# Front re-planned, rotor angles on GpSimd, row 1's up half on VectorE, and idle matmuls ahead of row 0's transposed maxima

**Profiler page.** How to read it: one execution, slowest core, us unless ns; L and a number is a source line. 1 busy time by engine, 2 the same in 40 slices (tenths; PEclk the granted TensorE clock), 3 DMA queues, 4 the chain that set the end, 5 groups by cost and what they waited for, 6 DMA issues and landing times.

```text
span 209.7 us, 2924 instructions; the slowest of 8 cores (204.2 to 209.7 us)
## 1 busy us (share of the span) xinstructions
PE 185.9 (89%) x970; PEld 141.5 (67%) x970; DVE 149.0 (71%) x283; ACT 121.6 (58%) x208; POOL 83.1 (40%) x81
## 2 busy tenths in 40 slices
PE   6388999989988999999999999897989977999592
PEld 6266964854446457897876878686877855887480
DVE  4449367668873598469782429869999999997231
ACT  1213495068215797999998999996553553410031
POOL 5516800000011000566225581424779959684100
PEclk9855555589975799999999999999999999999757
DMA  5712433369940000000000000000000000000000
GB/s 115 177 12 41 100 102 101 101 177 289 278 179 0 3 0 0 3 0 0 2 0 3 0 3 0 0 3 0 0 0 0 2 0 3 0 0 0 3 25 25
DMA packets 12042, 9.15 MB, mean 44 GB/s; under 512 B 1214, under 2 KB 11004, under 8 KB 12028
## 3 DMA queue, kind: packets, MB, share of 16 engines
q1 hardware_dynamic: 11072, 8.73, 15.1%
q10 hardware_dynamic: 700, 0.21, 0.9%
q0 software_dynamic: 256, 0.04, 0.2%
HBM read 6.35 MB, written 0.26 MB: 32 GB/s over the span
## 4 chain that ended last, share of the span: by engine, by line
PE 48%; DVE 13%; ACT 13%; issue 11%; POOL 9%; DMA 4%; ACTq 1%; POOLq 0%; DVEq 0%
PE ring L854 8%; POOL prod L491 4%; DMA x<-in_L_attn_rel_emb_dram 4%; PE ring L758 3%; PE ring L714 3%; PE ring L810 3%; PE pa L870 3%; PE side L810 2%; ACT gsc L1337 2%; PE pa L771 2%; DVE prod L1982 2%; PE side L582 2%; ACT gsc L1343 2%; PE pb L771 2%; POOL prod L483 2%
## 5 line engine op out<-in xcount | busy, mean ns | idle before, releaser
L854 PE MATMUL ring<-ht,wgu 128*128 128x256 f32 x128 | 31.0, 386 | 0.8 <-DVE upc L1922 0.5
L854 PEld LDWEIGHTS ring<-ht,wgu 128*128 128x128 f32 x128 | 24.2, 196 | 4.7 <-issue 2.2
L916 PE MATMUL pb<-prod,wo 128*128 128x256 f32 x96 | 23.6, 382 | 0.9 <-POOL prod L491 0.8
L466 POOL TENSOR_TENSOR x<-xt,ya 128x256 f32<-128x256 f32 x2 | 1.5, 726 | 51.7 <-ACT ya L1307 51.7
L916 PEld LDWEIGHTS pb<-prod,wo 128*128 128x128 f32 x96 | 17.9, 190 | 4.5 <-POOL prod L491 1.7
L483 POOL TENSOR_TENSOR prod<-o_raw,rotors 128x512 f32<-128x512 f32 x12 | 15.5, 1304 | 4.8 <-PE pb L916 4.4
L474 POOL TENSOR_TENSOR gsc<-gsc,rows 128x512 f32<-128x512 f32 x8 | 11.5, 1444 | 14.9 <-ACT gsc L1343 14.9
L491 POOL TENSOR_TENSOR prod<-prod,rotors 128x512 f32<-128x512 f32 x12 | 15.2, 1275 | 4.1 <-DVE prod L1982 4.1
L447 POOL TENSOR_TENSOR rstd<-veps,mhalf 128x2 f32<-128x2 f32 x8 | 6.8, 845 | 25.4 <-DVE veps L1793 17.6
L870 PE MATMUL pa<-upc,wdown 128*128 128x256 f32 x64 | 16.0, 382 | 0.0
L1287 ACT ACTIVATE prob<-ring 128x1024 f32<-128x1024 f32 x12 | 12.0, 1025 | 3.9 <-PE ring L758 3.3
(11 more groups left out here) (323 smaller groups left out, 431.7 us busy)
## 6 DMA issues: line engine op xcount, KB each, us to landing
wgu<-_L_ffn_gate_up_proj_dram SPq DMA_DIRECT2D x1, 2048.0 KB, 11.2
rows<-qk_part SPq DMA_DIRECT2D x18, 64.0 KB
sc_all<-qk_part SPq DMA_DIRECT2D x16, 64.0 KB
wo<-in_L_attn_Wo_dram SPq DMA_DIRECT2D x1, 512.0 KB, 12.9
wk<-in_L_attn_Wk_dram SPq DMA_DIRECT2D x1, 512.0 KB, 7.1
wv<-in_L_attn_Wv_dram SPq DMA_DIRECT2D x1, 512.0 KB, 6.2
upc<-in_L_wmod_dram SPq DMA_DIRECT2D x1, 384.0 KB, 5.8
x_in<-in_L_attn_x_dram SPq DMA_DIRECT2D x2, 128.0 KB, 3.1
```

The lines of the kernel that those rows point to most:

```text
L854: last = mm(ring[:, n % 2, g * 512 + j * L:g * 512 + (j + 1) * L], lhsT=wgu[:, 2 * n + j, g:2 * D:2], rhs=ht[:, b, :], start=True, stop=Tr ...
L916: last = mm(pb[:, 0:L], lhsT=wo[:, (n - 1) // 2, 2 * c + j, :], rhs=prods[(b * CC + c) % 3][:, n - 1, j * L:(j + 1) * L], start=(c == 0 an ...
```

**Timings so far.**

| what | before |
|---|---|
| median of 3 runs | 213.53 us (211.55 to 214.06) |
| profiled execution: its own time | 211.69 us |
| its span, slowest core (core 2) | 209.7 us (cores 204.2 to 209.7) |
| PE, DVE, ACT, POOL busy in the span | 89%, 71%, 58%, 40% |
| granted TensorE clock, 20 to 40 us | 0.50 |
| granted TensorE clock, 100 to 180 us | 1.00 |
| angle passes on DVE (L1731, L1737, L1742), 84 to 95 us | 4.7 + 1.4 + 2.3 us |
| POOL busy, 30 to 60 us | 0.00 us |
| gate and up matmuls, first at | 81.3 us |

**Task.**

```python
# layer 0, attention: 16 heads of 8 columns, per row of the batch
q, k, v = split(h @ Wqkv + bqkv)
scores = (q @ k.T + pad(q @ rel_emb.T)) / sqrt(8)
x = x + ga * (softmax(scores) @ v @ Wout + bout)
# layer 0, experts
w = softmax over the top 4 of (h @ router_w + router_b)
gate = minimum(gu[..., ::2], 7.0);  up = clip(gu[..., 1::2], -7.0, 7.0)
act = (up + 1.0) * gate * sigmoid(1.702 * gate)
x = x + gb * sum_e w_e * (act_e @ down_e + bias_e)
# layer 1, attention: 16 heads of 64 columns, t = position
rotors = exp(1j * t * freqs);  k = exp(1j * 10 * (h @ Wk))
mem = cumsum(v * rotors), out_pos = real(mem * conj(rotors)) / sqrt(t)   # and the same with the shifted k
x = x + ga * ((out_pos * g0 + out_assoc * g1) @ Wo)
# layer 1, feed-forward: r = sigmoid(xr @ W_r.T), out = r * (relu(xk @ W_k.T)^2 @ W_v.T)
```

**Change tried.**

- Front: row 0's first parts of q and k are written from PSUM (`part_q` on ScalarE, and a VectorE operation), its second parts by VectorE (`second_part`). The rows tile has its axes exchanged, so that one transfer can carry q and k together (`copy_both`): row 0 then has 6 main and 9 rest transfers where it had 8 and 10. The relative embedding is one transfer on the sync queue where it was two on ScalarE's; small loads go from GpSimd's queue to ScalarE's and the sync queue. `heads_hot` is made once, in four pieces, and copied to row 1 by a transfer. The modulations and other small matmuls stand elsewhere in TensorE's order.
- `warm` ahead of `turn_max(0)`: before, nine idle matmuls stood directly ahead of it. Now eight do, followed by the twelve modulation passes of layer 1.
- Rotor angles: two scaled subtractions and a clip move from VectorE to GpSimd, the absolute value to ScalarE.
- Experts of row 1: `up` and `clip_up` of ScalarE go, and row 1 uses `up_first` and `last_first` of VectorE as row 0 does.
- The orders of all engines behind the front are rearranged as well, and 17 idle matmuls stand in the tail where 9 stood.

```diff
+        def copy_row(eng, b, n, m, r, step, end, done):
+
+            rows = (q_rows[b], k_rows[b])[n]
+            eng.dma_start(rows[r:end:step, :, :], qk_part[:, b, m, n, :]).then_inc(SET[done + str(b)], 16)
+
+        def copy_both(eng, b, m, r, step, end, done):
+
+            both = (rows_0, rows_1)[b]
+            eng.dma_start(both[r:end:step, :, :, :].rearrange("p h n t -> p h (n t)"), qk_part[:, b, m, :, :].rearrange("p n t -> p (n t)")).then_inc(SET[done + str(b)], 16)
+
...
             def spread(b):
 
                 need(sp, "part0", b, 1)
-                for n, m, r in ((0, 0, 0), (1, 0, 0), (0, 0, 1), (1, 0, 2)):
-                    main_row(sp, b, n, m, r)
-                need(sp, "part1", b, 1)
-                for n, m, r in ((1, 1, 1), (0, 1, 2)) + ((0, 1, 3), (1, 1, 3)) * b:
-                    main_row(sp, b, n, m, r)
+                if b == 0:
+                    main_row(sp, 0, 0, 0, 1)
+                    sp.wait_ge(*upto("k0"))
+                    main_both(sp, 0, 0, 0)
+                else:
+                    main_row(sp, 1, 0, 0, 1)
+                    main_row(sp, 1, 1, 0, 2)
+                    main_both(sp, 1, 0, 0)
+                second_ready(sp, b)
+                main_both(sp, b, 1, 3)
+                main_row(sp, b, 0, 1, 2)
+                if b == 1:
+                    main_row(sp, 1, 1, 1, 1)
...
+            load(rel_in[:, :, :], rel_emb[0:NT * P, :].rearrange("(p n) d -> p n d", n=NT), "ld_rel")
...
+            sp.wait_ge(*upto("hot_3"))
+            sp.dma_start(k_rows[1][0:HR, :, :], k_rows[0][0:HR, :, :]).then_inc(SET["rest1"], 16)
...
             def rest(b):
 
                 need(pool, "part0", b, 1)
+                need(pool, "q_sb", b, 1)
+                need(pool, "k_sb", b, 1)
                 need(pool, "part2", b, 0)
-                need(pool, "part1", b, 0)
                 pool.tensor_tensor(qk_rest[:, :, :], qk[:, b, :, :], qk_part[:, b, 0, :, :], ALU.subtract).then_inc(S["rest0"], 1)
 
             def rest_2(b):
 
-                need(pool, "part1", b, 1)
+                second_ready(pool, b)
                 need(pool, "rest0", b, 1)
                 pool.tensor_tensor(qk_part[:, b, 2, :, :], qk_rest[:, :, :], qk_part[:, b, 1, :, :], ALU.subtract).then_inc(S["part2"], 1)
+
+            def turns_off(c):
+
+                pool.wait_ge(*upto("whole" if c == 1 else "ang_1"))
+                if c == 1:
+                    pool.wait_ge(*upto("m2_ps"))
+                pool.tensor_scalar(off, whole, -(C1, C2)[c - 1], None, ALU.mult).then_inc(*mark("off_%d" % c))
+
+            def angles(c):
+
+                pool.wait_ge(*upto("off_%d" % c))
+                pool.tensor_tensor(ang, ang, off, ALU.add).then_inc(*mark("ang_%d" % c))
+
+            def angles_clip():
+
+                pool.wait_ge(*upto("ang_2"))
+                pool.tensor_scalar(ang, ang, PI_IN, -PI_IN, ALU.min, ALU.max).then_inc(*mark("ang"))
 
             def residual1(b):
...
             inverse_columns()
+            value_slots()
             iotas()
             deviation(0, "1")
-            load_small()
             deviation(1, "1")
             rest(0)
-            load_rest()
             rest_2(0)
             rest(1)
+            kept()
             rest_2(1)
+            turns_off(1)
+            angles(1)
+            turns_off(2)
             residual1(0)
             deviation(0, "2")
+            angles(2)
+            angles_clip()
             residual1(1)
...
 
-            warm(11, ring[:, 0, 0:512])
+            warm(8, ring[:, 0, 0:512])
+            head_1(0)
             turn_conditions()
-            head_1(0)
+            modulations(0, 0, 2, "m0_ps")
+            head_3(0)
             turn_rel()
             turn_qk_bias()
-            modulations(0, 0, 2, "m0_ps")
-            head_3(0)
             head_5(0)
+            head_1(1)
+            warm(1, ring[:, 0, 0:512])
+            head_3(1)
             head_6(0)
-            head_1(1)
             warm(3, ring[:, 0, 0:512])
-            head_3(1)
             head_5(1)
             turn_columns()
-            modulations(0, 2, 6, "m1_ps")
-            head_6(1)
-            modulations(1, 0, 6, "m2_ps")
             first_scores(0)
             first_scores(1)
-            turn_bias()
+            head_6(1)
+            warm(1, side[:, 0:512])
             first_scores(2)
-            turn_ffn()
-            turn_inv()
             first_scores(3)
             first_scores(4)
-            warm(1, side[:, 512:1024])
+            modulations(0, 2, 6, "m1_ps")
             first_scores(5)
             first_scores(6)
             first_scores(7)
-            warm(9, side[:, 512:1024])
+            warm(8, pb[:, :])
+            modulations(1, 0, 6, "m2_ps")
             turn_max(0)
-            warm(2, ring[:, 0, 512:1024])
+            turn_bias()
+            turn_ffn()
...
+            def part_q():
+
+                need(act, "qk_ps", 0, 1)
+                act.wait_ge(*upto("bcol"))
+                af(qk_part[:, 0, 0, 0, :], head_bank[0][:, 0:L], ACT.Identity, scale=float(DH) ** -0.5,
+                   bias=bq[:, 0:1]).then_inc(S["part0"], 1)
...
-            def up(b, n):
-
-                need(act, "gu_ps", b, n + 1)
-                need(act, "dn", b, n - NU + 1)
-                for j in range(2):
-                    af(upc[:, n % NU, j * L:(j + 1) * L], ring[:, n % 2, 512 + j * L:512 + (j + 1) * L], ACT.Relu, scale=-1.0,
-                       bias=gub_t[:, 1, 2 * n + j:2 * n + j + 1]).then_inc(S["upr" + str(b)], 1)
-
-            def clip_up(b, n):
-
-                ups_read(act, b, n)
-                af(upc[:, n % NU, :], upc[:, n % NU, :], ACT.Relu, scale=-1.0, bias=up_top[:, 0:1]).then_inc(S["upc"], 1)
-
...
-            def heads_hot(b):
+            def heads_hot(n):
 
                 dve.wait_ge(*upto("slot_of"))
-                nc.vector.tensor_copy(k_rows[b][0:HR, :, :], slot_of[0:HR, :].rearrange("p (h a) -> p h a", a=1)
-                                      .to_broadcast([HR, H, L])).then_inc(*mark("hot_" + str(b)))
+                nc.vector.tensor_copy(k_rows[0][0:HR, 4 * n:4 * n + 4, :], slot_of[0:HR, 4 * n:4 * n + 4]
+                                      .rearrange("p (h a) -> p h a", a=1).to_broadcast([HR, 4, L])).then_inc(*mark("hot_%d" % n))
...
+                if b == 0:
+                    tt(qk_part[:, 0, 0, 1, :], key_bank[0], relb[:, :], ALU.add).then_inc(*mark("k0"))
+                tt(qk[:, b, 1, :], key_bank[b], relb[:, :], ALU.add).then_inc(S["k_sb"], 1)
+                if b == 0:
+                    need(dve, "part0", 0, 1)
                 ts(qk[:, b, 0, :], head_bank[b][:, 0:L], bcol[:, 0:1], float(DH) ** -0.5, ALU.add, ALU.mult).then_inc(S["q_sb"], 1)
-                tt(qk[:, b, 1, :], head_bank[b][:, L:2 * L], relb[:, :], ALU.add).then_inc(S["k_sb"], 1)
+
+            def second_part():
+
+                need(dve, "part0", 0, 1)
+                dve.wait_ge(*upto("k0"))
+                need(dve, "q_sb", 0, 1)
+                need(dve, "k_sb", 0, 1)
+                tt(qk_part[:, 0, 1, :, :], qk[:, 0, :, :], qk_part[:, 0, 0, :, :], ALU.subtract).then_inc(*mark("p1"))
 
...
-            mean_weights()
             columns_of_time()
-            zero_rel()
             slots()
             stats(0)
             moments(0)
-            value_slots()
             conditions()
+            conditions_t()
             qk_weights()
             rel_columns()
+            normal(0)
             qk_bias_rows()
-            conditions_t()
+            first_modulation()
+            stats(1)
+            gate_rows()
+            moments(1)
+            heads_hot(0)
+            qk_bias()
+            rel_bias()
+            normal(1)
+            heads_hot(1)
+            head_5(0)
+            second_part()
+            row_of_time()
             small_constants()
-            stats(1)
-            normal(0)
-            qk_bias()
-            first_modulation()
-            rel_bias()
-            moments(1)
-            row_of_time()
-            head_5(0)
-            normal(1)
-            kept()
             head_6(0)
-            gate_rows()
-            heads_hot(0)
             head_5(1)
-            head_6(1)
-            small_tables()
+            heads_hot(2)
             columns()
             maxima(0)
             maxima(1)
@@ -2075,151 +2089,155 @@
             maxima(6)
             maxima(7)
             split_max(0)
+            heads_hot(3)
+            small_tables()
+            rows_of_max(0)
+            mix_weights()
+            modulations()
             weights()
-            mix_weights()
-            rows_of_max(0)
-            modulations()
+            head_6(1)
+            bias_of_out()
+            inverse_roots()
+            mean_weights()
             maxima_1(0)
             maxima_1(1)
-            heads_hot(1)
             maxima_1(2)
             maxima_1(3)
             maxima_1(4)
```

(200 more changed lines are left out.)

404 lines of the change are left out of this document (173 added, 231 removed).

**Effect.** Run time went up by 7.7%.

| what | before | after |
|---|---|---|
| median | 213.19 us (4 runs) | 229.88 us (4 runs, 228.78 at the lowest) |
| ratio | | 1.077, 95% interval 1.065 to 1.089 |
| span of the slowest core in the profiled execution | 209.7 us | 228.3 us |
| row 0's transposed maxima leave PSUM (ScalarE to `m_sb`) | 42.1 us | 37.0 us |
| row 1's transposed maxima leave PSUM | 63.5 us | 72.5 us |

In some runs of these kernels a few cores are granted a clock of 0.72 to 0.80 and the time is 10 us or more longer (247.91 us in one of the four after, 231.07 in one of before's 19 in a later series), and the ratios, unlike the medians, leave such runs out.

What follows compares the result with a forecast made beforehand. It took a chain of small steps, with TensorE at half speed, to bound the kernel until about 43 us, and ScalarE (98% busy) the experts. 213.5 - 5 (front) - 3.5 (up half) = 205.0 us, range 199.5 to 211.0.

Steps and rivals of the forecast that it cites:

- GpSimd is idle from 30 to 60 us and can hold the angles: Behind the front: GpSimd has free time there for the rotor angle passes moved off VectorE; no cost was counted.
- The front's gain: Up to row 0's transposed maxima: first scores start 6 to 8 us sooner, less added idle work; 5 us net.
- the idle matmuls' cost: Ahead of row 0's maxima transposes: eight idle matmuls and twelve modulation passes lose some 4.6 us where 2.4 were lost.
- half speed until about 43 us: In the front: TensorE is granted half speed while the kernel waits on a chain of small steps.
- The up half's gain: Experts: moving row 1's up half takes 12.1 us off ScalarE, of which TensorE lets 3 to 4 through; 3.5 counted.
- relief for VectorE: Experts: VectorE, 66% busy, loses the angle passes (8.4 us) while gaining row 1's up operations and a dearer product.
- The strongest way to slower: Up operations delay VectorE's memory work 10 us, idle passes cost 4, merged-transfer waits lose the front's gain: 219 us.
- the chance of slower: Whole kernel: slower by over 2% was given 0.08, within 2% 0.20, faster by over 2% 0.72.

**Why the prediction was wrong.**

It forecast 205.0 us; 229.9 us were measured. Point by point:

- **The step that failed: "GpSimd is idle from 30 to 60 us and can hold the angles."** That GpSimd had nothing to do there was true, and it finished three of the passes by 55.2 us. But the five passes, each one instruction over 2048 columns (5.38, 4.50 and 5.36 us for the first three), hold VectorE off, a cost that the prediction put at nothing. Between 39.9 and 55.2 us five small VectorE operations took 3.48, 1.70, 4.26, 5.13 and 1.82 us; with the angle passes back on VectorE the same five took 0.17, 0.17, 0.17, 0.22 and 0.41 us. That is the main cause of the slowdown: the passes back on VectorE alone bring 229.9 us to 215.3, 14.6 of the 16.7 us; the passes alone on GpSimd in the kernel before bring 213 us to about 227.5; and the same passes in pieces of 256 columns bring 229.9 to 212.9, though GpSimd then works longer. It isn't the whole miss: at 212.9 us, with next to nothing held, the kernel is still 7.9 us above the forecast and 1.9 above its range.
- **Which operations are held.** Those held take all their input from SBUF; those that read PSUM ran through, unless they stood behind a held one, as the fifth of the list above did. In the second group of passes (GpSimd from 82.05 to 88.56 us) the timeline of VectorE in the changed kernel shows both:

```profile
82.88 0.42 DVE L1810 TENSOR_TENSOR cent<-cent,pa 128x256 f32<-128x256 f32 x1 [1.60 <-PE pa L724]
...
85.09 0.26 DVE L1910 MAX8 top<-lg 128x8 f32<-128x20 f32 x2
85.39 1.24 DVE L1912 TENSOR_TENSOR lsh<-lg,top 128x32 f32<-128x32 f32 x1
...
86.99 1.68 DVE L1922 SCALAR_TENSOR_TENSOR exm<-repl,ex 128x16 f32<-128x16 f32 x2
```

  The first has one input in PSUM (`pa`) and takes 0.42 us under a running pass; the two of `MAX8`, which read one small input in SBUF, take 0.26 us under it. The other two kinds have two inputs in SBUF and end at 86.63 and 88.67 us, with the passes' ends at 86.59 and 88.56. The Trainium skill, "SBUF — State Buffer", section "Who interferes with whom", says that VectorE and GpSimd share a port pair under an exclusive lock, which concerns VectorE's instructions with two SBUF inputs and those in a two-port mode, and that the later one blocks fully. The trace agrees for the operations with an input in PSUM and for those with two in SBUF, and mostly on how long they are held; one of them, at 39.93, got free after 3.48 us, 1.72 us before the pass ended. The two held at 43.45 and 45.49 us have one tensor in SBUF as input, and no trace shows whether they ran in a two-port mode.
- **How 15 us on VectorE became 24 us.** The small operations stood ahead of row 1's values and maxima, so TensorE waited 6.18 us for one of them and was busy for 4.1 of the 10 us from 40 to 50. The traces of the slowest cores separate the 24.4 us that the attention stretches lost. Against the kernel with the angle passes back, whose slowest core was granted the same 0.50 of the clock from 50 to 70 us, the changed kernel needs 12.3 us more from row 0's maxima to row 1's and 2.7 us more from there to the experts: that is the hold, with the lower clock that came along with it from 70 to 80 us (0.50 for 0.86). The other 9.4 us stay with the passes back. They go mostly with the clock: a core of that same execution that was granted 1.00 needs 10.1 us less for the two stretches, 38.4 us, where a core of before at the same 1.00 needs 35.8; these 2.6 us belong to the new order. The wait isn't shown to be what made the clock fall, as it fell with the passes back too, where TensorE was busy for 9.84 of the 10 us from 40 to 50.
- **The front's gain, put at 5 us net, was sized about rightly and came, and then went.** Row 0's maxima left PSUM at 37.0 us for 42.1 on the slowest cores (4.2 us sooner by the medians), with the idle matmuls' cost about as forecast (4.3 us behind the split for some 4.6). It didn't reach the kernel's time. Even with the angle passes back, the kernel takes 215.3 us where before takes 213.1. Of cores at full clock from 50 us on, one of before takes 204.2 us and one with the passes back 199.8, so there the change as a whole gains 4.4 us; but seven of the eight cores with the passes back were granted 0.50 from 50 to 70 us, a longer stretch than in before, whose slowest core had 1.00 until 60, and they took 211.5 us or more. The prediction carried the front's gain to the end unchanged and didn't ask what clock the new order would be granted there. Why the new order is granted less on most cores stays open. (Of before, the prediction read half speed until about 43 us; in the first 10 us 0.95 was granted.)
- **The idle matmuls were a real cost, but a small one.** Leaving them out gives 2.4 us in the changed kernel, and 3.2 us with the angle passes back.
- **The up half's gain, put at 3.5 us, was some 2.5 us, and the slowest core lost most of it to the clock.** From the first gate and up matmul to the end before takes 128.5 us. In the changed kernel three cores, granted 1.00 there, take 126.0 to 126.1 us; the slowest was granted 0.59 in its first 5 us and takes 127.8. The 2.5 us are those of the move and of the new order behind the front together. Within the new order the move is worth more: with the angle passes on VectorE, putting row 1's up half back on ScalarE cost 8.6 us by the medians, and 132.8 us for 126.0 in that stretch on cores at full clock. The working counted as relief for VectorE there the angle passes (8.4 us), but in before they ran from 69.0 to 83.1 us on the slowest core, nearly all ahead of the experts (the table of before has 84 to 95 us), and the last of them, 2.3 us, moves to ScalarE and not to GpSimd.
- **The strongest way to slower was named with other reasons.** It had VectorE's later memory work, the idle passes and the merged transfers, and gave 219 us, where 10, 4 and the front's 5 us on top of 205.0 make 224. It did not contain GpSimd's hold on VectorE, and the chance of slower, 0.08, was too low for a change that puts 22 us of long instructions beside an engine that feeds TensorE.

**What to carry to other kernels.**

An idle GpSimd isn't free room: before moving work there, list what VectorE does in those microseconds with inputs in SBUF, and who waits for it. If it must go there, cut it: eight instructions of 256 columns took 7.25 us for 5.38 and held an operation for 0.23 us at most, and that alone was worth 17 us. And a gain ahead of a stretch where TensorE's clock is at stake counts only when the trace shows what clock the slowest of the eight cores is granted behind it.

**What the runs showed of the hardware.**

- A VectorE operation on 2 columns (`mods<-mods,cols`) took 5.13 us beside a GpSimd pass of 2048 columns, 0.21 us beside pieces of 256, eight of which filled 7.25 us, and 0.22 us with GpSimd idle. Over the five small operations the holding fell from 15.3 us to 0.3, by much more than seven eighths.
- GpSimd's two kinds of tensor-scalar pass over the same 128x2048 differ: the multiplication by a constant, to another tile, took 5.38 us, the clip with two constants, in place, 1.89 us, on all eight cores within 0.02 us.
- Cores of one execution with the same program split by the granted clock: 199.8 us at a mean of 0.943 against 211.5 to 213.3 us at 0.855 to 0.878. In the kernel with the angles back and no idle matmuls the profiled execution had seven cores at 197.3 to 202.2 us and one at 208.8, so one core's clock can set the kernel's time.
